# Attention's first blocks: PV four steps behind the scores, every block turned through DRAM

**Trace summary.** How to read it: one execution, slowest core, us unless ns; L and a number is a source line. 1 busy time by engine, 2 the same in 40 slices (tenths; PEclk the granted TensorE clock), 3 DMA queues, 4 the chain that set the end, 5 groups by cost and what they waited for, 6 DMA issues and landing times.

```text
span 826.0 us, 12667 instructions
## 1 busy us (share of the span) xinstructions
PE 819.4 (99%) x4198; PEld 698.1 (85%) x4198; DVE 591.0 (72%) x982; ACT 386.7 (47%) x957; POOL 264.5 (32%) x239
## 2 busy tenths in 40 slices
PE   9999999999999999999999999999999999999998
PEld 7888888888888888888888888888888888888997
DVE  6865835845857787777777777767776777688873
ACT  5643633542552355845444544454445444473221
POOL 0000000000000002955555555555555555352221
PEclk9999999999999999999999999999999999999999
DMA  8446546748976446476766666667656655750331
GB/s 307 182 153 207 171 153 212 214 153 183 225 262 190 145 159 232 142 234 187 208 204 185 183 209 204 179 192 210 205 168 203 208 169 173 236 191 1 80 113 64
DMA packets 126464, 150.67 MB, mean 182 GB/s; under 512 B 13120, under 2 KB 80576, under 8 KB 126144
## 3 DMA queue, kind: packets, MB, share of 16 engines
q1 hardware_dynamic: 126400, 149.87, 59.3%
HBM read 97.91 MB, written 51.91 MB: 181 GB/s over the span
## 4 chain that ended last, share of the span: by engine, by line
PE 98%; DMA 1%; issue 0%; SPq 0%; ACT 0%; DVEq 0%; DVE 0%
PE ps L1324 18%; PE ps L1326 18%; PE ps L1325 18%; PE ps L1466 7%; PE ps L1468 7%; PE ps L1467 7%; PE ps L1432 7%; PE ps L1377 7%; PE ps L1517 1%; PE ps L1516 1%; PE ps L1515 1%; PE ps L1562 1%; PE ps L1561 1%; PE ps L1560 1%; PE ps L1335 1%; PE ps L1333 1%
## 5 line engine op out<-in xcount | busy, mean ns | idle before, releaser
L639 ACT ACTIVATE part<-ps 128x512 f32<-128x512 f32 x138 | 82.6, 598 | 294.7 <-PE ps L1326 294.7
L545 POOL TENSOR_TENSOR probs<-probs,row_scale 128x512 f32<-128x512 f32 x64 | 67.5, 1055 | 183.0 <-DVE row_scale L1160 182.8
L545 POOL TENSOR_TENSOR bias_mask<-room,mask_neg 128x512 f32<-128x512 f32 x64 | 74.3, 1162 | 123.1 <-DMA room<-bias 123.1
L1466 PE MATMUL ps<-wo_hi,at_hi 128*128 128x512 f32 x256 | 102.4, 400 | 0.0
L790 ACT ACTIVATE probs<-probs,neg_max 128x128 f32<-128x128 f32 x256 | 99.1, 391 | 3.2 <-DVE neg_max L1143 3.1
L1468 PE MATMUL ps<-wo_hi,at_lo 128*128 128x512 f32 x256 | 100.2, 391 | 0.0
L1467 PE MATMUL ps<-wo_lo,at_hi 128*128 128x512 f32 x256 | 99.6, 389 | 0.0
L1102 DVE TENSOR_TENSOR resid<-ps,resid 128x512 f32<-128x512 f32 x128 | 84.9, 684 | 18.5 <-PE ps L1468 18.4
L1324 PE MATMUL ps<-wide_hi,kw_hi 128*128 128x512 f32 x224 | 96.5, 431 | 0.0
L1326 PE MATMUL ps<-wide_hi,kw_lo 128*128 128x512 f32 x224 | 87.9, 392 | 0.0
L1325 PE MATMUL ps<-wide_lo,kw_hi 128*128 128x512 f32 x224 | 87.5, 391 | 0.0
(11 more groups left out here) (137 smaller groups left out, 1697.5 us busy)
## 6 DMA issues: line engine op xcount, KB each, us to landing
k_room<-stage SPq DMA_DIRECT2D x64, 256.0 KB, 2.2
v_room<-stage SPq DMA_DIRECT2D x64, 256.0 KB, 2.6
room<-k_room SPq DMA_DIRECT2D x64, 256.0 KB, 2.9
room<-v_room SPq DMA_DIRECT2D x64, 256.0 KB, 3.4
turn_room<-blocks_t SPq DMA_DIRECT2D x248, 64.0 KB, 1.8
probs_t<-turn_room SPq DMA_DIRECT2D x62, 256.0 KB, 3.9
kraw<-wqk SPq DMA_DIRECT2D x30, 512.0 KB, 5.0
room<-wv SPq DMA_DIRECT2D x16, 512.0 KB, 5.9
```

The lines of the kernel that those rows point to most:

```text
L545: return nc.gpsimd.tensor_tensor(o, a, b, op)
L639: return nc.scalar.activation(o, i, ACT.Copy)
L1466: pe.matmul(ps_o[i][:, :], ah, wh, start=(h == 0), stop=False)
```

**Timings so far.**

- median time: 826.46 us
- time of the profiled execution: 827.87 us
- its span: 826.0 us
- TensorE matmul busy: 819.4 us, 99%
- VectorE busy: 591.0 us, 72%
- ScalarE busy: 386.7 us, 47%
- GpSimd busy: 264.5 us, 32%
- TensorE's share of the chain that ended last: 98%
- granted TensorE clock: 0.999

**Computes.**

```python
h = layernorm(x)
n = rmsnorm(h) * ln_weight
q, k, v = n @ w_q.T, ctx @ w_k.T, ctx @ w_v.T      # 32 heads of 128
p = softmax(where(mask, q @ k.T + position_bias, -inf))
p = where(mask, p, 0)
x = x + h + (p @ v) @ w_out.T
y = layernorm(x)
scores = sum_d((y @ Wq.T) * (y @ Wk.T)) / sqrt(32)  # 8 experts of 32
w = softmax(scores)
x = x + y + y @ W.T + b + sum_e(w_e * (y @ A_e.T) @ Bm_e.T)
```

**Modification.** In steps 4 to 7 PV stands four steps behind the scores, not three; step 8 has two PVs and step 9 two output products, and from there the order is that of before. All blocks but the last five are turned through DRAM, none by TensorE at the head, and the blocks rotate over four rooms in DRAM, not two, with a semaphore for each parity. In steps 4 to 7 the load of a turned block is issued at the start of the step after the next, ahead of the next block's stores. The first two loads of K are issued one store earlier. One VectorE sum of each pair of heads (`c22_sum`) moves from the fourth step to the third, and the first `wo_low` to the end of its step. At the end of the kernel the last transpose of the routed `u` is issued ahead of the adapters of the batch before, and VectorE's `u_low` of it ahead of that batch's result. Two semaphores of early loads become one (that part and renamed indices of the last layer are left out below).

```diff
-
-HEAD_TURNS = 3
+CATCH_UP = 2 * NB
+
 TAIL_TURNS = BLOCKS - 5
+ROOMS = 4
...
         stat_room = nc.dram_tensor("stat_room", (1, 2 * B * P), F32, kind="Internal").ap()
-        turn_room = nc.dram_tensor("turn_room", (2, P, HALF * P), F32, kind="Internal").ap()
+        turn_room = nc.dram_tensor("turn_room", (ROOMS, P, HALF * P), F32, kind="Internal").ap()
...
         pt_done, pt_copied = sem("pt_done"), sem("pt_copied")
-        blocks_turned, blocks_out, probs_turned = sem("blocks_turned"), sem("blocks_out"), sems("probs_turned", 2)
+        blocks_turned, blocks_out, probs_turned = sem("blocks_turned"), sems("blocks_out", 2), sems("probs_turned", 2)
         pv_done, at_hi_done, at_lo_done = sem("pv_done"), sem("at_hi_done"), sem("at_lo_done")
...
         def by_pe(s):
-            return s < HEAD_TURNS or s >= TAIL_TURNS
+            return s >= TAIL_TURNS
...
-            return s + 1 if s < HEAD_TURNS else HEAD_TURNS + s - TAIL_TURNS + 1
+            return s - TAIL_TURNS + 1
...
-            return (s - HEAD_TURNS - (s - HEAD_TURNS) % 2) // 2 + 1
+            return s // 2 + 1
+
+        def pv_of(s):
+
+            if s < CATCH_UP:
+                return (s - LAG - 1,) if s > LAG else ()
+            return (s - LAG - 1, s - LAG) if s == CATCH_UP else (s - LAG,)
+
+        def outputs_of(s):
+
+            if s <= CATCH_UP:
+                return (s - LAG - 3,) if s >= LAG + 3 else ()
+            return (s - LAG - 3, s - LAG - 2) if s == CATCH_UP + 1 else (s - LAG - 2,)
...
-            return {1: ps_o[1], BLOCKS - 3: ps[3]}.get(s, ps_pv)
+            return ps[3] if s == BLOCKS - 3 else ps_pv
         def turn_bank(s):
-            return ps_o[s % 2] if s < HEAD_TURNS else (ps[0], ps[2])[(s - TAIL_TURNS) % 2]
+            return (ps[0], ps[2])[(s - TAIL_TURNS) % 2]
...
-            return TAIL_TURNS - HEAD_TURNS + b - FIRST_ROOM_Y + 1
+            return TAIL_TURNS + b - FIRST_ROOM_Y + 1
+
+        def y_place(b):
+
+            return (TAIL_TURNS + b - FIRST_ROOM_Y) % 2
...
-            return sum(s % 2 == b % 2 for s in range(HEAD_TURNS, TAIL_TURNS)) + (b - FIRST_ROOM_Y) // 2 + 1
+            return (TAIL_TURNS + b - FIRST_ROOM_Y) // 2 + 1
         def turned_y(b):
-            return probs_t[:, b % 2, :].rearrange("p (c b q) -> p b c q", c=P // SQUARE, b=C)
+            return probs_t[:, y_place(b), :].rearrange("p (c b q) -> p b c q", c=P // SQUARE, b=C)
...
                     spill(n + 1, 0)
+                else:
+
+                    for cell in range(4):
+                        sp.wait_ge(spilled[0][cell], 16)
+                    sp.wait_ge(x_lo_done, 1)
+                    sp.wait_ge(x_summed, 1)
+                    load_k(0)
+                    load_k(1)
                 spill(n, 3)
...
-
-            for cell in range(4):
-                sp.wait_ge(spilled[0][cell], 16)
-            sp.wait_ge(x_lo_done, 1)
-            sp.wait_ge(x_summed, 1)
-            load_k(0)
-            load_k(1)
             sp.wait_ge(x_summed, 4)
...
-            def store_squares(parity):
-                rows = turn_room[parity].rearrange("(k c) (q f) -> c k q f", c=SQUARE, f=P)
+            def store_squares(s):
+                rows = turn_room[s % ROOMS].rearrange("(k c) (q f) -> c k q f", c=SQUARE, f=P)
                 for q in range(P // SQUARE):
-                    sp.dma_start(rows[:, :, q, :], blocks_t[SQUARE * q:SQUARE * (q + 1), parity, :].rearrange(
-                        "p (k f) -> p k f", f=P)).then_inc(blocks_out, 16)
+                    sp.dma_start(rows[:, :, q, :], blocks_t[SQUARE * q:SQUARE * (q + 1), s % 2, :].rearrange(
+                        "p (k f) -> p k f", f=P)).then_inc(blocks_out[s % 2], 16)
             def store_blocks(s):
-                sp.wait_ge(blocks_turned, s - HEAD_TURNS + 1)
-                if room_turns(s) > 1:
-                    sp.wait_ge(probs_turned[s % 2], 16 * (room_turns(s) - 1))
-                store_squares(s % 2)
+                sp.wait_ge(blocks_turned, s + 1)
+                if s >= ROOMS:
+                    sp.wait_ge(probs_turned[s % 2], 16 * room_turns(s - ROOMS))
+                store_squares(s)
+
+            def load_turned(s):
+                sp.wait_ge(blocks_out[s % 2], 64 * room_turns(s))
+                if s >= 2:
+                    sp.wait_ge(pv_done, s - 1)
+                sp.dma_start(probs_t[:, s % 2, :], turn_room[s % ROOMS]).then_inc(probs_turned[s % 2], 16)
...
                 sp.wait_ge(blocks_turned, y_trip(b))
-                sp.wait_ge(probs_turned[b % 2], 16 * (y_load(b) - 1))
-                store_squares(b % 2)
-                sp.wait_ge(blocks_out, 64 * y_trip(b))
+                sp.wait_ge(probs_turned[y_place(b)], 16 * (y_load(b) - 1))
+                store_squares(y_place(b))
+                sp.wait_ge(blocks_out[y_place(b)], 64 * y_load(b))
...
                     sp.wait_ge(yt_lo, b - 1)
-                sp.dma_start(probs_t[:, b % 2, :], turn_room[b % 2]).then_inc(probs_turned[b % 2], 16)
-
-            def load_turned(s):
-                sp.wait_ge(blocks_out, 64 * (s - HEAD_TURNS + 1))
-                sp.wait_ge(pv_done, s - 1)
-                sp.dma_start(probs_t[:, s % 2, :], turn_room[s % 2]).then_inc(probs_turned[s % 2], 16)
+                sp.dma_start(probs_t[:, y_place(b), :], turn_room[y_place(b)]).then_inc(probs_turned[y_place(b)], 16)
...
                 g, j = s // NB, s % NB
+                if LAG < s < CATCH_UP:
+                    load_turned(s - 2)
                 if s > 0 and not by_pe(s - 1):
...
                     sp.dma_start(bm_sb, f_bm).then_inc(bm_in, 16)
-                if LAG <= s < BLOCKS - 1:
-                    sp.wait_ge(pv_done, s - 2)
-                    load_v(s + 1)
-                if s > 0 and not by_pe(s - 1):
+                for v in pv_of(s):
+                    if v + 4 < BLOCKS:
+                        sp.wait_ge(pv_done, v + 1)
+                        load_v(v + 4)
+                if s == CATCH_UP:
+                    load_turned(s - 2)
+                if (0 < s < LAG or s >= CATCH_UP) and not by_pe(s - 1):
                     load_turned(s - 1)
...
                     copy(fka_hi[:, :, E * DK:KA], fa_raw).then_inc(fka_hi_done, 1)
-                if s == 2:
-                    probs_out(0)
                 if n < UNITS:
                     (t1_copy, u2_copy, u3_copy, c21_copy)[j](n)
-                if s in (3, 4):
-                    probs_out(s - 2)
-                if s >= LAG:
-                    at_high(s - LAG)
+                for v in pv_of(s):
+                    at_high(v)
                 exponentials(s)
...
                 dve.wait_ge(probs_ready, s + 1)
-                if s >= HEAD_TURNS + 2:
-                    dve.wait_ge(blocks_out, 64 * (s - HEAD_TURNS - 1))
+                if s >= 2:
+                    dve.wait_ge(blocks_out[s % 2], 64 * (room_turns(s) - 1))
                 nc.vector.transpose(blocks_t[:, s % 2, :].rearrange("p (k b q) -> p k b q", k=P // SQUARE, b=HALF),
...
                     c11_sum(n)
-                if j == 3 and n < UNITS:
-                    c22_sum(n)
-                if s >= LAG + 3:
+                if s != CATCH_UP + 2:
+                    for p in outputs_of(s - 1):
+                        add_output(p)
+                else:
+
...
                                         negate=True).then_inc(max_done, 1)
+                if j == 2 and n < UNITS:
+                    c22_sum(n)
                 if s > 0 and not by_pe(s - 1):
                     turn_blocks(s - 1)
-                if j == 3 and g < G - 1:
+                if j == 3 and 0 < g < G - 1:
                     wo_low(g)
...
                     dve.wait_ge(hidden_done, B)
-                if s >= LAG:
-                    at_low(s - LAG)
+                if s == CATCH_UP + 1:
+                    add_output(s - LAG - 3)
+                for v in pv_of(s):
+                    at_low(v)
                 if g == G - 1 and j >= 2:
...
                                         row_valid[:, HALF * half:HALF * (half + 1)], ALU.mult).then_inc(scale_done, 1)
+                if s == NB - 1:
+                    wo_low(0)
                 if s == NB * (G - 1) + 1:
...
                 dve.wait_ge(y_done, b + 1)
-                dve.wait_ge(blocks_out, 64 * (y_trip(b) - (1 if b < FIRST_ROOM_Y + 2 else 2)))
-                nc.vector.transpose(blocks_t[:, b % 2, :].rearrange("p (k b q) -> p k b q", k=P // SQUARE, b=C),
+                dve.wait_ge(blocks_out[y_place(b)], 64 * (y_load(b) - 1))
+                nc.vector.transpose(blocks_t[:, y_place(b), :].rearrange("p (k b q) -> p k b q", k=P // SQUARE, b=C),
                                     y_sb[b % 2].rearrange("p (b k c) -> p k b c", b=C, c=SQUARE)).then_inc(blocks_turned, 1)
...
                     add_output(BLOCKS - 1)
+                if b == B - 1:
+                    u_low(b)
                 if b > 0:
                     result(b - 1)
```

(52 more changed lines are left out.)

**Effect.** The kernel needs nearly the same time, 0.15% more.

The change made the kernel slower, not faster: 827.93 us (median), beside 826.53 us for the kernel before in the same comparison. The ratio is 1.0015, with a 95% interval of 1.001 to 1.0021, so about 1.2 us, where 2 us less had been forecast. One of the 22 executions of the changed kernel took 906.84 us at a granted clock of 0.851 and is left out of the ratio; the other 21 took 826.73 to 829.17 us.

What follows compares the result with a forecast made beforehand. The prediction took TensorE, busy 99% of the span, to bound the kernel. Its terms, 1.3 + 1.0 + 0.5 - 0.8 = 2.0 us less, took 826.46 us to 824.4 us, range 822.8 to 826.3.

Steps and rivals of the forecast that it cites:

- TensorE's three turns of blocks: Head of the attention: TensorE no longer turns three blocks, 0.44 us of the engine each, 1.3 us less.
- The wait of PV of block 3 for its trip through DRAM: First PV whose block came through DRAM: its 1.01 us wait should vanish, with PV four steps behind and an earlier load.
- The shorter end of the kernel: End of the kernel: u's last transpose, with 0.37 us idle, is covered by three matmuls due anyway, some 0.5 us less.
- The new waits: Early steps and the step with two PVs: blocks 1 and 2 late, second PV waiting about 0.3 us; together 0.8 us more.
- VectorE's moved work: Attention steps: moving a VectorE sum into another step was taken as off the path, with no time in the sum.
- The strongest rival: Early DRAM trips, queued with K and V loads, delay two or three PVs over 1 us each: about 827.5 us; no separate chance.

**Why the prediction was wrong.**

The forecast was 824.4 us, 2 us less than before, as the sum of four terms: TensorE's three turns of blocks, a wait for DRAM that ends, a shorter end of the kernel, less 0.8 us of new waits. The kernel took 827.93 us beside 826.53.

**The main cause.** The second PV of the attention waits for VectorE. PV of block 1 lost its own PSUM bank, the place where TensorE puts its result, and now writes where block 0 was written, so VectorE must first have read block 0 out (the operation at_lo). That read stands behind a step of softmax work in VectorE's program: the data were ready at 340.10 us, and the read ran from 344.23 to 344.88. Before the change it had ended 0.93 us ahead of PV of block 1 (341.40 and 342.33 us). After it, it ended 2.23 us later, counted from PV of block 0, and PV of block 1 was due 0.61 us earlier, as TensorE turned no blocks. TensorE sat idle 1.90 us, 2.06 us counted in starts, and some 0.5 us behind that its granted clock fell to the lower of its two levels, 1.2 GHz, for some 3.4 us. The way to the next scores took 3.94 us, not 2.28, which cost 1.66 us more. In the profiled execution these 3.7 us outweigh the gain. With the bank given back, and nothing else, the kernel took 826.36 beside 826.63 us; with the wait kept but filled with dummy products the clock did not fall, that part of the work took 2.36 us, not 3.94, and the kernel 827.15 us. The kernel before with the same shared bank took 826.8 beside 826.63 us: the bank hurts only together with the later PVs.

**TensorE's three turns of blocks, 1.3 us less: right.** 12 matmul instructions of TensorE are gone. The step from the scores of step 2 to those of step 3 took 2.72 us with a turn and 2.27 without.

**The wait of PV of block 3 for its trip through DRAM, 1.0 us less: right.** It no longer occurs.

**The shorter end of the kernel, 0.5 us less: about right.** From the start of the last transpose to the last matmul it takes 1.27 us; the same work took 1.91 us before. From the scores of step 10 to its last matmul TensorE gained 0.59 us, and the span gained 0.39 us from step 10 on.

**The new waits, 0.8 us: wrong, and this is the step that failed.** With the slow clock that one of them brought they came to 4.30 us in the profiled execution. The prediction put them on the DRAM trips of blocks 1 and 2 and on step 8, where the second of two PVs waits until VectorE has read the first. The trips were in time: with PV of block 1 back in a bank of its own, it started 2.28 us after the scores of its step, the time that the scores and the product between them take. The second PV of step 8 did wait about 0.3 us, as estimated, but by luck: the long wait ahead of it had held TensorE back, and with that one gone the same handover cost 1.76 us. Missed was that the same handover of the one bank holds at block 1. The diff showed it: the bank of block 1 is struck out, and the wait on at_lo starts from block 1, not 3. I checked this handover in step 8 and not where it first appears, and I took VectorE's moved work as off the path, when its order sets the time of that read: with VectorE's first wo_low put behind it, it came 1.13 us earlier and the wait shrank from 1.90 to 0.76 us. The clock behind an idle stretch had no term in the sum at all.

**The strongest rival, early DRAM trips that land late for two or three PVs by more than 1 us each, about 827.5 us: near in time, but by luck.** Its cause did not occur: no PV of the changed kernel waited for its load.

**Where the forecast gain was.** From the scores of step 1 to those of step 10, 2.33 us left (three turns of 0.44 us and the DRAM wait of 1.01). Added are 2.06 (the wait), 1.66 (the clock), 0.28 (the second PV of step 8) and 0.30 us (an output waiting for VectorE), which makes +1.97; the traces show +1.85. That part of the gain was there is shown by freeing the three handovers one by one. With the bank alone the wait moved to the second PV of step 8, 1.76 us. With VectorE's read ahead of that PV moved up in its program it moved to the load of block 6, 2.47 us, and the kernel took 829.02 beside 826.91 us. With that load issued 6 to 7 us earlier as well, it took 825.35 beside 826.54 us, 0.9987 of the time before: in the forecast direction, at about half its size. The stretch was then 1.08 us shorter than before the change, not 2.33. 0.76 us went in step 6 (6.69 us, 5.93 in the changed kernel), and steps 8 and 9 stayed as long as in the changed kernel (8.57 and 10.57 us, and 8.56 and 10.53), with no wait over 0.3 us in them.

**How often the clock fell.** Only one execution was profiled; for the others the mean granted clock is known. Some 3.4 us at half speed in 826 make 0.998, an estimate from the profiled one. In 21 executions of the changed kernel, 12 show a granted clock of 0.998 and average 828.5 us, 8 show 1.000 and average 827.3 us, and one shows 0.949 and took 827.45 us, which stays unexplained. So the slow clock accounts for about 1.2 us where it occurs; the idle time and the rest keep the kernel behind in the others too. In 60 executions of the kernel before, and in 33 of the changed kernel with the bank given back, the wait filled or wo_low moved (11 each), none is below 0.999. Which execution is hit was not settled.

**What to carry to other kernels.**

When a change shifts a consumer by a step or takes a buffer away, list every handover of that buffer (each place where one engine must have read it before another writes it again), at its first use too, and find the releasing instruction in the program order of the engine that releases it, not only its duration. A microsecond saved on an engine that is busy 99% of the time is kept only as far as the next handover has slack; free that one and look at the next, which may be on another engine or on the DMA queue. Idle time in a dense matmul stream can be paid twice, once as idle and once as slow clock behind it.

**What the runs showed of the hardware.**

- A wait of 1.90 us in a stream that had been dense was followed, some 0.5 us after work had resumed, by 3.4 us at half clock, while waits of 1.01, 1.36, 1.76 and even 2.47 us in the other kernels' profiled executions had full clock behind them. Of the unprofiled executions of the kernel with the 2.47 us wait, five of seven show a mean clock of 0.997 or 0.998, and 12 of 21 do with the 1.90 us wait. So the same kernel keeps its clock in one execution and seems to lose it in the next; what decides is open.
- VectorE's row_scale, 128x4 elements, took 1.36 us at 339.28 and 0.16 us a step later. GpSimd was forming kw_lo from 338.23 to 340.62 in the first case; the small operation ended when that did. The Trainium skill, SBUF — State Buffer, section "SBUF: two separate sides", says that a VectorE operation with two SBUF inputs and a GpSimd operation that reads SBUF hold a shared pair of ports exclusively, the later one being blocked; these rows agree. It is 0.94 of the 2.23 us by which VectorE's read of block 0 came later than before the change.
- The load of a turned block took a median of 3.9 us to land in the changed kernel, but with the reads of blocks 0 and 4 out of the way, PV of block 6 had to wait until 6.3 us after the issue of its load, when the DMA engines were full (share 1.01).
